# A transformer block on one core: the order of its front, key, y and up stages rewritten

## What was changed

It changes no result and no amount of the large matmuls. The filler matmuls after the first transposes go from 5 to 2, and the gate's modulation columns (GA) move ahead of the first keys, as 128-wide products in bank 6, with their weights loaded ahead of the last half of x. The key sums become one running sum on VectorE, without the last addition on GpSimd; `wa` reads `a` out of PSUM. The steps of the key rotation, the gates and the sums are interleaved. In the y stage the transposes of a pair come ahead of the wait for `wa`; `gate_norm` works by token halves. VectorE scales pairs 0, 1 and 3 of the second norm, ScalarE pair 2, and ScalarE forms `neg_mean_rstd` itself. The quantising of w1 and w2 is cut by columns into three parts each, and that of w3 into two. ScalarE takes over four `hm_hi` copies; VectorE takes over two low parts from GpSimd. `hid` gets 12 buffers for 3.

```diff
-KEEP_WARM = 5
+KEEP_WARM = 2
...
+            sp.dma_start(wm[:, GA, :, :], wm_in[:, GA, :, :]).then_inc(wm_ga_loaded, 16)
             sp.dma_start(x[:, 4:8, :], xv[:, 4:8, :]).then_inc(x_loaded[2], 16)
-            sp.dma_start(wm[:, GA, :, :], wm_in[:, GA, :, :]).then_inc(wm_ga_loaded, 16)
...  ScalarE
+            def high_hm(layer, i):
+                n = layer * PAIRS + i
+                act.wait_ge(hm_ready, KC * (n + 1))
+                nc.scalar.activation(hm_hi[:, :, pair_cols(i)], hm[:, :, pair_cols(i)], ACT.Identity
+                                     ).then_inc(hm_hi_ready, KC)
...
-            signs(0)
             abs_sums(1)
-            spread_rows(2, misc[:, GB_ROW:GB_ROW + D], 1)
             signs(1)
+            spread_rows(2, gb_rows, 1)
             abs_sums(2)
-
-            norm_apply(1, 0)
+            signs(2)
             act.wait_ge(mod_b_ready, 3)
             modulate(1, 0)
             modulate(1, 1)
-            signs(2)
+            high_hm(1, 1)
...  VectorE
+            dve.wait_ge(w_kv_loaded, 16)
+            w_hi_part(1, slice(0, 2 * D))
             dve.wait_ge(mod_summed, 2)
...
             dve.wait_ge(a_summed, 1)
-            nc.vector.tensor_copy(a[:, :], bank[6][:, 0:KC]).then_inc(a_ready, 1)
-            dve.wait_ge(a_ready, 1)
...
+            both = slice(0, KC)
+            quantise(0, both, slice(0, 2 * P))
...
             add_y(0)
             norm_stats(1, 0)
+            add_y(1)
+            norm_apply(1, 0)
+            norm_stats(1, 1)
             threshold(1)
-            add_y(1)
-            quantise(1, 0, 1)
-            norm_stats(1, 1)
-            quantise(1, 1, 2)
-            threshold(2)
+            quantise(1, both, slice(0, REST + 2 * P))
             norm_apply(1, 1)
-            split_hm(1, 0)
+            high_hm1(0, 0)
+            high_hm1(0, 1)
+            low_hm(1, 0)
             add_y(2)
-            split_hm(1, 1)
+            quantise(0, both, slice(2 * P, 4 * P))
+            low_hm(1, 1)
+            quantise(1, both, slice(REST + 2 * P, REST + 4 * P))
             norm_stats(1, 2)
-            add_y(3)
-            norm_stats(1, 3)
+            quantise(0, both, slice(4 * P, HID))
...
+            product(0)
+            add_y(3)
+            norm_stats(1, 3)
+            product(1)
+            quantise(1, both, slice(REST + 4 * P, HID))
+            norm_apply(1, 3)
+            product(2)
+            product(3)
+            low_hm(1, 2)
+            product(4)
+            hid_lo_part(0)
+            low_hm(1, 3)
+            product(5)
+            for n in range(1, 4):
+                hid_lo_part(n)
+            threshold(2)
+            quantise(2, slice(0, 3), slice(0, D))
+            product(6)
...  GpSimd
-                nc.gpsimd.tensor_tensor(neg_mean_rstd[:, layer, pair], neg_mean[:, layer, pair], rstd[:, layer, pair],
-                                        ALU.mult).then_inc(norm_ready, 1)
...
-            pool.wait_ge(kv_summed, TILES - 2)
-            nc.gpsimd.tensor_tensor(kv_sum[:, 0, :], kv_sum[:, 0, :], kv_sum[:, 1, :], ALU.add
-                                    ).then_inc(kv_total_ready, 1)
...  TensorE
             keep_warm(bank[6], KEEP_WARM)
+            pe.wait_ge(wm_ga_loaded, 16)
+            first_mod_columns(GA)
             kv_first_pair()
-            pe.wait_ge(wm_ga_loaded, 16)
-            pe.wait_ge(mod_a_ready, 2)
-            mod_columns(GA, SB)
...
-            pe.wait_ge(wa_ready, KC)
-            pe.wait_ge(hg_ready, KC)
-            y_pair(0, 0, 1)
-            y_pair(1, 0, 1)
-            pe.wait_ge(rows_ready, 2)
-            gamma(1)
-            y_pair(2, 0, 1)
-            gamma(2)
-            turn(1, 0)
-            y_pair(3, 0)
-            pe.wait_ge(x1_ready, 1)
-            turn(1, 1)
-            y_pair(3, 1)
+            pe.wait_ge(hg_ready, KC)
+            y_turned(0, 0, 1)
...
+            pe.wait_ge(wa_ready, KC)
+            y_product(0, 0)
+            y_product(0, 1)
+            y_turned(1, 0, 1)
+            y_product(1, 0)
+            gamma(1)
...
+            y_product(1, 1)
...
+            y_turned(2, 0, 1)
+            y_product(2, 0)
+            y_product(2, 1)
             turn(1, 0)
+            y_turned(3, 0, 1)
+            y_product(3, 0)
+            pe.wait_ge(x1_ready, 2)
             turn(1, 1)
+            y_product(3, 1)
...
+            first_pair, second_pair = slice(0, 2 * P), slice(2 * P, 4 * P)
             pe.wait_ge(hm_lo_ready, PAIRS + 1)
...
+            for n in (0, 1):
+                up(n, first_pair)
+            pe.wait_ge(hm_lo_ready, PAIRS + 2)
+            for n in (0, 1):
+                up(n, second_pair).then_inc(up_done, 1)
+            for n in (2, 3):
+                up(n, slice(0, N)).then_inc(up_done, 1)
+            pe.wait_ge(x1_ready, 3)
+            turn(1, 2)
+            up(4, slice(0, N)).then_inc(up_done, 1)
+            pe.wait_ge(x1_ready, 4)
+            turn(1, 3)
+            up(5, slice(0, N)).then_inc(up_done, 1)
+            pe.wait_ge(hm_ready, KC * (PAIRS + 3))
+            gamma(2)
+            pe.wait_ge(hm_lo_ready, PAIRS + 3)
+            for n in (HC, HC + 1, HC + 2):
+                up(n, first_pair)
+            pe.wait_ge(hm_lo_ready, 2 * PAIRS)
+            for n in (HC, HC + 1, HC + 2):
+                up(n, second_pair).then_inc(up_done, 1)
+            for n in range(HC + 3, len(ORDER)):
+                up(n, slice(0, N)).then_inc(up_done, 1)
```

More of the change, by code:

```diff
@@ L148, in adaln_block @@
         misc = bank[7]
-        MOD0, G0, GB_ROW = 0, 32, D
+        MOD0, G0 = 0, 32
         kv_bank = [bank[(4, 5, 0, 1)[t % 4]] for t in range(TILES)]
         q_bank = [(bank[2], bank[3]), (bank[4], bank[5])]
[L152 to L155, removed]
+        y_bank = bank[0:4]
+        turn_bank = [[bank[i] for i in (0, 1, 2, 3)], [bank[i] for i in (6, 1, 2, 3)]]
+        up_bank = [(bank[4], bank[5]), (bank[6], bank[7]), (bank[0], bank[1])]
+        down_bank = [bank[i] for i in (2, 3, 4, 5, 6, 7, 0, 1)]
+        a_cols, gb_rows, gamma_w3 = bank[6][:, 0:KC], bank[5][:, 0:D], bank[2][:, 0:1]
         x_loaded = [sem(f"x_loaded{i}") for i in range(3)]
@@ L277, in norm_apply @@
                 src = (x, x1)[layer]
-                act.wait_ge(norm_ready, layer * PAIRS + i + 1)
+                nth = ACT_NORMS.index((layer, i)) + 1
+                act.wait_ge(neg_mean_ready, nth)
+                act.wait_ge(rstd_ready, layer * PAIRS + i + 1)
+                for t in (2 * i, 2 * i + 1):
+                    nc.scalar.activation(neg_mean_rstd[:, layer, t:t + 1], neg_mean[:, layer, t:t + 1], ACT.Identity,
+                                         scale=rstd[:, layer, t:t + 1]).then_inc(norm_ready, 1)
                 if layer == 1:
                     act.wait_ge(xn_ready, TILES + 2 * i)
+                act.wait_ge(norm_ready, 2 * nth)
                 for t in (2 * i, 2 * i + 1):
@@ L340, in q_cross, with gate_norm @@
                                          bias=bq[a0:a0 + HALF, 0:1]).then_inc(q_crossed, 1)
-            def gate_norm(k):
+            def gate_norm(h):
                 act.wait_ge(gate_ready, 1)
                 act.wait_ge(gated_bo_ready, 1)
-                nc.scalar.activation(hm[:, k, :], hm[:, k, :], ACT.Identity, bias=gated_bo[:, k:k + 1],
-                                     scale=rows_src[:, 0, k:k + 1]).then_inc(hg_ready, 1)
+                for k in range(KC):
+                    nc.scalar.activation(hm[:, k, cols(h)], hm[:, k, cols(h)], ACT.Identity, bias=gated_bo[:, k:k + 1],
+                                         scale=rows_src[:, 0, k:k + 1]).then_inc(hg_ready, 1)
             q_cross(0)
@@ L372, in hid_hi_part, with sigmoid @@
                 act.wait_ge(hid_ready, n + 1)
-                nc.scalar.activation(hid_hi[r, j, cols(h)], hid[r, n % 3, :], ACT.Identity).then_inc(hid_hi_ready, 1)
-            for n, (h, j) in enumerate(ORDER):
+                nc.scalar.activation(hid_hi[r, j, cols(h)], hid[r, n, :], ACT.Identity).then_inc(hid_hi_ready, 1)
+            def sigmoid(n):
+                h, j = ORDER[n]
                 r = unit_rows(j)
@@ L380, in _ @@
                 nc.scalar.activation(sig[r, n % 3, :], up_bank[n % 3][0][r, :], ACT.Sigmoid).then_inc(sig_ready, 1)
[L381 to L385, removed]
+            sigmoid(0)
+            sigmoid(1)
+            norm_apply(1, 2)
+            sigmoid(2)
+            hid_hi_part(0)
+            sigmoid(3)
+            modulate(1, 2)
+            high_hm(1, 2)
+            sigmoid(4)
+            hid_hi_part(1)
+            modulate(1, 3)
+            high_hm(1, 3)
+            sigmoid(5)
+            for n in range(2, 6):
+                hid_hi_part(n)
+            for n in range(6, len(ORDER)):
+                sigmoid(n)
+                if n >= 7:
                     hid_hi_part(n - 1)
-                if n == 1:
-                    modulate(1, 2)
             hid_hi_part(len(ORDER) - 1)
```

(176 more changed lines are left out.)

139 lines of the change are left out of this document (53 added, 86 removed).

## The program it belongs to

```python
sa, ca, ga, sb, cb, gb = split(silu(c) @ wmod)      # six rows of 256; ga, gb: sign * max(|g|, 0.25)
h = layernorm(x) * (1 + ca) + sa
Q, K, V = split(h @ W_in.T + b_in)                  # 256 -> 3 * 256
Q, K = rope(Q, 128), rope(K, 128)
A = sum over tokens of K / max(|K|, 1e-12) * V      # one row of 256
x = x + ga * ((A * Q) @ W_out.T + b_out + h)
h = layernorm(x) * (1 + cb) + sb
w = clip(round(w / (mean|w| + 1e-8)), -1, 1)        # for w1, w2 (704 x 256) and w3 (256 x 704)
x = x + gb * ((sigmoid(h @ w1.T) * (h @ w2.T)) @ w3.T)
```

## Baseline

| | before |
|---|---|
| time, median of three runs | 87.0 us |
| time of the profiled execution | 87.04 us |
| its span in the profile | 85.2 us |
| PE busy | 77.5 us (91%) |
| VectorE (DVE) busy | 70.5 us (83%) |
| ScalarE (ACT) busy | 51.2 us (60%) |
| GpSimd (POOL) busy | 18.4 us (22%) |
| granted TensorE clock | 1.0 of full speed |

### One profiled run, no edit

How to read it: one execution, slowest core, us unless ns; L and a number is a source line. 1 busy time by engine, 2 the same in 40 slices (tenths; PEclk the granted TensorE clock), 3 DMA queues, 4 the chain that set the end, 5 groups by cost and what they waited for, 6 DMA issues and landing times. The chain is left out here.

```text
span 85.2 us, 1352 instructions
## 1 busy us (share of the span) xinstructions
PE 77.5 (91%) x439; PEld 65.9 (77%) x439; DVE 70.5 (83%) x185; ACT 51.2 (60%) x96; POOL 18.4 (22%) x34
## 2 busy tenths in 40 slices
PE   3989899999999999989994799999999999999940
PEld 2749576887888887958884599888788878999930
DVE  2044899969999999999999789869999999998560
ACT  0631626969998449999945493989867388400000
POOL 4004070644322082000054402566000000000000
PEclk9999999999999999999999999999999999999999
DMA  0899999999600000000000000000000000003351
GB/s 18 149 360 420 416 399 413 416 407 405 268 4 0 0 0 0 4 0 0 0 8 0 0 0 0 0 0 0 0 0 12 0 0 0 0 0 130 116 185 62
DMA packets 3322, 8.93 MB, mean 105 GB/s; under 512 B 370, under 2 KB 754, under 8 KB 3316
## 3 DMA queue, kind: packets, MB, share of 16 engines
q1 hardware_dynamic: 3168, 8.78, 27.3%
q10 hardware_dynamic: 148, 0.07, 0.4%
HBM read 7.81 MB, written 1.05 MB: 104 GB/s over the span
## 5 line engine op out<-in xcount | busy, mean ns | idle before, releaser
L971 PE MATMUL bank<-hm_hi,w12q 128*128 128x512 f32 (+1 forms) x52 | 14.8, 366 | 0.0
L971 PE MATMUL bank<-hm_lo,w12q 128*128 128x512 f32 (+1 forms) x52 | 14.4, 358 | 0.0
L704 POOL TENSOR_TENSOR rstd<-var_eps,minus_half 128x2 f32<-128x2 f32 x8 | 6.4, 795 | 30.5 <-DVE neg_mean L410 30.5
L271 ACT ACTIVATE hm<-bank,mod,scale 128x256 f32<-128x256 f32 x16 | 8.2, 565 | 4.5 <-PE bank L774 3.6
L1013 PE MATMUL bank<-w3q,hid_hi 128*128 128x256 f32 x48 | 10.7, 283 | 0.0
L971 PEld LDWEIGHTS bank<-hm_lo,w12q 128*128 128x128 f32 x52 | 9.1, 188 | 1.7
L971 PEld LDWEIGHTS bank<-hm_hi,w12q 128*128 128x128 f32 x52 | 9.0, 188 | 1.4
L1020 PE MATMUL bank<-w3q,hid_lo 128*128 128x256 f32 x40 | 9.9, 283 | 0.0
L400 DVE BATCH_NORM_STATS2 stats<-x 128x6 f32<-128x256 f32 x16 | 6.0, 417 | 4.2 <-DMA x<-x_in 4.1
L380 ACT ACTIVATE sig<-bank 128x512 f32<-128x512 f32 (+1 forms) x12 | 7.1, 593 | 3.3 <-PE bank L971 3.3
L373 ACT ACTIVATE hid_hi<-hid 128x512 fp32r<-128x512 f32 (+1 forms) x12 | 7.6, 631 | 2.3 <-DVE hid L660 2.0
(11 more groups left out here) (105 smaller groups left out, 162.2 us busy)
## 6 DMA issues: line engine op xcount, KB each, us to landing
w<-w_in SPq DMA_DIRECT2D x2, 704.0 KB, 9.4
wm<-wm_in SPq DMA_DIRECT2D x3, 256.0 KB, 5.3
wm<-wm_in SPq DMA_DIRECT2D x1, 768.0 KB, 12.0
w<-w_in SPq DMA_DIRECT2D x1, 768.0 KB, 15.1
out<-x SPq DMA_DIRECT2D x3, 256.0 KB, 2.1
x<-x_in SPq DMA_DIRECT2D x2, 256.0 KB, 5.5
w_kv<-w_kv_in SPq DMA_DIRECT2D x1, 512.0 KB, 6.1
x<-x_in SPq DMA_DIRECT2D x1, 512.0 KB, 7.1
```

Of the source, the lines that this page charges most:

```text
L271: nc.scalar.activation(hm[:, k, pair_cols(i)], turn_bank[layer][i][:, k * 2 * P:(k + 1) * 2 * P], ACT.Identity, bias=mod[:, shift_c, k:k + ...
L704: nc.gpsimd.tensor_tensor(rstd[:, layer, pair], var_eps[:, layer, pair], minus_half[:, :], ALU.pow).then_inc(rstd_ready, 1)
L971: last = nc.tensor.matmul(up_bank[n % 3][m][:, cs], w12q[:, k, c0[m]:c0[m] + P], t[:, k, h * N + cs.start:h * N + cs.stop], start=(i == 0 ...
```

## Timing with the edit

Change in run time: -2.6%.

The changed kernel takes 84.65 us (median of four, 84.50 to 84.67) where the kernel before takes 86.9 us, now the median of four runs as well: a ratio of 0.9735, 95% interval 0.9701 to 0.9769. The span of the profiled execution falls from 85.2 to 82.7 us. Single runs of the kernel before lay between 86.32 and 87.22 us in all the measurements together, but for one of 88.94 us in a slower state at a lower granted clock, which is not counted.

A forecast was written before the change was run, and what follows sets the result against it. The prediction took TensorE to bound the kernel; gains of 0.5 + 0.4 + 1.6, about 2.5 us, less 0.5 us for new short waits, gave about 2.0 us and a time of 85.0 us, range 83.8 to 87.0.

The forecast's parts named there:

- TensorE is the limit: From first keys to last down product: TensorE bounds the kernel; the change gains only what it idles or spends on small work.
- still for only about 2 us: TensorE from the first keys at 10.9 us to the last down product at 82 us: claimed total standstill.
- The front: Key stage on TensorE: GA columns (0.95 us) leave the stretch between the keys, replacing three of five fillers; gain about 0.5 us.
- the chain of pair 1: Between the keys: it becomes the limit once the GA columns leave, so only about 0.5 us of 0.95 us counts.
- The wait for wa: TensorE's 0.42 us wait goes, with VectorE's work put behind or gone and transposes filling it; counted as 0.4 us.
- the gate steps and the copy: VectorE ahead of wa: gate steps, threshold and copy of a come behind it or go, so the 0.42 us wait goes.
- The waits for the second norm: TensorE's waits of 1.16 and 0.50 us: nearly all of 1.66 us goes, pair 1's norm some 2 us earlier; counted 1.6.
- The reason given: Second norm: VectorE is late with x1, first quantising all of w1, 1.81 us, of which about 0.65 us stays.
- The second reason: Second norm: pair 0 waits for GpSimd's second step, put at 1.44 us of ScalarE idle, which is gone.
- 0.5 us off for new waits in the up stage: Up stage: quantising and two low parts load VectorE, already nine tenths busy; new short waits cost 0.5 us.
- products stay just ahead of the banks that TensorE wants: Up stage: despite VectorE's added work, products keep ahead of TensorE's bank needs, so only 0.5 us of short waits.
- The sum: Whole kernel: 0.5 + 0.4 + 1.6, about 2.5 us, less 0.5 us for new waits, about 2.0 us of gain.

## Looking back

### Why the prediction was right in its sum and wrong in three of its terms

The main cause of the outcome is that VectorE reaches the second norm earlier. Its key stage is interleaved, so that no step of the key rotations waits for the one right before it, and only the first part of w1 is quantised ahead of x1. With VectorE's key stage in blocks again, and the second gate ahead of wa, the kernel took 85.74 us instead of 84.65, with w1 quantised whole 85.24, with the scaling of pair 0 back on ScalarE 85.08. TensorE starts the up stage 3.96 us earlier than in the kernel before and ends 2.5 us earlier.

- **TensorE is the limit, and only its idle time and small work can be had.** Right: it starts each stage earlier by the waits and small work that went or moved, and its large matmuls take what they took. A delay of VectorE counts only where it makes TensorE wait: with the key stage in blocks wa came 1.99 us later and the kernel took 1.09 us more. But "still for only about 2 us" counted only the three long waits (2.08 us). The starts show shorter ones too, of 0.2 to 0.3 us each, and those went as well.
- **The front, forecast 0.5 us, measured 1.16 us at the start of the queries.** The step that was forecast, the GA columns out from between the keys, fits the 0.54 us that went between the first and the second key pair, and the chain of pair 1 did become the limit there (a wait of 0.39 us). With fillers and GA columns both put back the kernel took 0.39 us more (85.04 us), in part perhaps for an x that landed late. Left out was that the first keys start 0.38 us earlier, where the high part of w_kv is now copied while VectorE waits for the modulation columns, ahead of the first pair's high part, which starts at 10.00 us instead of 10.42; the last 0.24 us fall between the second key pair and the queries. Neither was run alone.
- **The wait for wa, forecast 0.4 us, measured 1.10 us between the queries and the y transposes.** The wait of 0.42 us went. The term was too small, since it saw VectorE as late only there. Another 0.29 us went at the sums for the column a, which in the kernel before began at 34.10 us, when VectorE's last product of keys and values ended (34.05 us); and the transposes of the gate's rows, 0.38 us, moved behind wa. The prediction named the gate steps and the copy; it did not see what the interleaving is worth. In blocks, an operation right behind the one it depends on starts 0.46 us after it instead of 0.33. Over the stage the two orders differ by 1.76 us (13.50 for 11.74, with a wait of half a microsecond in either), the wait for wa came back with 0.55 us, and the up stage started 0.8 us later relative to the y stage.
- **The waits for the second norm, forecast 1.6 us, measured 1.70 us between the y transposes and the up stage.** Right in size. Of the waits, 1.16 and 0.50 us, the first went and 0.45 us of the second stayed, though the scaling of pair 1 comes 3.74 us earlier and not some 2, since pair 1 still goes through x1, its sums, GpSimd's root and the scaling one after the other. The reason given, x1 late behind the quantising of w1, holds: quantised whole, it costs 0.59 us. The second reason took 1.44 us for GpSimd's second step, but that is how long ScalarE stood still; the step itself took 0.84 us (44.22 to 45.06 us), and no run puts it back. With only the scaling of pair 0 back on ScalarE the kernel took 0.43 us more. The Trainium skill says in its page Perfetto Trace Analysis, section Optimizing Scalar/DVE Operations, that where these engines are not saturated but cause bubbles on others, breaking up instructions may let work finish sooner; by that rule, this trace agrees, with 0.59 us for w1's quantising.
- **0.5 us off for new waits in the up stage, measured 1.46.** This is the step that failed: "products stay just ahead of the banks that TensorE wants". 0.62 us go at unit 8, 0.47 of them a wait for the product of unit 5, which stood on VectorE behind the low part of pair 3 and so behind ScalarE. Moved ahead alone, the wait only went on to unit 9 and the time stayed (84.66 us); with unit 6's product ahead too it went, and the time was 84.28 us. Another 0.51 us are the sum for w3's threshold, which stood before the first wait for the second norm and delayed nothing there (now the sum starts at 57.32 us, the next unit at 57.83). Units 0 and 1, split into halves in both kernels, take 0.21 us longer, and the new split of units 6, 7 and 8 costs 0.11 us. All but the wait are read from the starts of the rows; no run took them apart.
- **The sum.** 2.0 us were forecast, 2.25 measured. That they lie so close is in part luck, for the two errors have opposite signs: about 1.5 us too little on the way to the up stage (2.5 for 3.96) and about 1 us too little for what is given back (0.5 for 1.46).

TensorE's starts in units 0, 1 and 2, before and after:

```profile
49.83 0.59 PE L971 MATMUL bank<-hm_hi,w12q 128*128 128x256 f32 x2
...
53.66 0.62 PE L971 MATMUL bank<-hm_hi,w12q 128*128 128x512 f32 x2
```

```profile
45.87 0.60 PE L1033 MATMUL bank<-hm_hi,w12q 128*128 128x256 f32 x2
...
49.91 0.63 PE L1033 MATMUL bank<-hm_hi,w12q 128*128 128x512 f32 x2
```

### What to carry to other kernels

In a chain on one engine, put an independent operation between one and its user; the profile shows the chance as starts that lie further apart than between independent operations of the same size. Let only what the critical consumer needs stand ahead of it, and cut the rest by the order in which it will be used. After time is won in one stage, look at the next for the work that filled the old idle time and for products that stand behind something another engine must finish: moving one of them may only pass the wait on to the next.

### What the runs showed of the hardware

- On VectorE the same 128x256 addition is followed after 0.46 us by its user and after 0.33 us by an operation that does not need it. In both orders each operation signals a semaphore, and what differs is that the next one waits for it, at 0.13 us. The Trainium skill's page VectorE: DVE Perf Modes, section The DRAIN you can't avoid, has it that a semaphore after each operation costs nothing extra. No run here leaves a semaphore out; the 0.13 us are the price of waiting for one at once.
- Two running sums right behind each other into the same tile took 1.12 us here; in the kernel before, two sums into different tiles took 0.87 us. With an addition between them each took 0.48 us, and the next operation started 0.40 us after it. So one running sum for two is free only if something stands between its steps.
- VectorE's operation took longer beside one of GpSimd. In the kernel before, the two sine products of the last key pair took 1.03 us where those of the other pairs took 0.48 or 0.49, while GpSimd made its addition of the key sums, which the change takes out:

```profile
31.83 1.03 DVE L540 TENSOR_TENSOR ks<-kv_in,sink 128x128 f32<-128x128 f32 x2
```

```profile
31.72 0.79 POOL L733 TENSOR_TENSOR kv_sum<-kv_sum 128x256 f32<-128x256 f32 x1
```

- GpSimd's work on two elements per partition varied: the lower bound put on the sums of squares (`ssq_min`) took 2.40 us for the third pair, beside VectorE's sums and products, and 0.21 us for the first. The 2.40 us stand in the traces of all six kernels with the interleaved key stage; in blocks it took 0.32 us. These are its lines in the changed kernel:

```profile
18.06 0.21 POOL L782 TENSOR_SCALAR ssq_min<-ssq 128x2 f32<-128x2 f32 x1
...
24.66 2.40 POOL L782 TENSOR_SCALAR ssq_min<-ssq 128x2 f32<-128x2 f32 x1 [2.86 <-ACT sq_junk L332]
```

The Trainium skill's page SBUF — State Buffer, section Who interferes with whom, describes an exclusive port pair of VectorE and GpSimd; no run here separates its effect from other causes.
